# Post-attention layer norm of a transformer layer: four row chunks taken out of the next query block's projection and placed at the end of their own block

## Chip, cores and metric

The kernel runs on the 8 NeuronCores of one Trainium2 chip, every core with its own share of the rows and no exchange between cores. The metric is the device time of one execution, in microseconds (us), of the slowest core. Engines are written as the profile writes them: PE (TensorE matmul), ACT (ScalarE), DVE (VectorE), POOL (GpSimd), SP (SyncE, which here only issues DMAs; "SPq" in the rows).

## What is computed

One post-norm transformer layer on x of shape (4, 4096, 2048). The reference, cut to what matters:

```python
def _L0_attn_ref(x, ...):
    cq = _layernorm(x @ W_dq, q_ln_w, q_ln_b)          # 1024 wide
    Q, Qr = heads(cq @ W_uq), rope(heads(cq @ W_qr))   # 14 + 2 heads of 128
    ckv = _layernorm(x @ W_dkv, kv_ln_w, kv_ln_b)      # 1365 wide
    Kn, V = split(ckv @ W_ukv); Kr = rope(heads(x @ W_kr))
    scores = where(causal, q @ k.T / sqrt(128), -inf)
    return (softmax(scores) @ V) @ W_o.T
x1 = _layernorm(x + _L0_attn_ref(x, ...))
gate = silu((x1 @ w_gate) * s_gate); up = (x1 @ w_up) * s_up
out = _layernorm(x1 + ((gate * up) @ w_down) * s_down)
```

The change touches only when and how x1 is made from the attention output.

## The kernel before

A core takes one batch entry and every second group of 128 rows as queries: 2048 query rows against 4096 key rows. Five phases run one after the other with a barrier between them: `phase_wot` transposes W_o, `phase_a1` and `phase_a2` make the keys, values and their maxima and write them to DRAM, `phase_b` does queries, attention and x1, `phase_c` the feed-forward part and the second norm. Instructions of each engine run strictly in the order in which the Python code emits them; the DMAs that SP or POOL issue are instructions of these orders too, and a semaphore wait in front of one holds everything behind it on its engine. `Ctx.dma` (L102 to L114) adds a wait to every DMA that opens a group (`first=True`): all DMAs that were earlier counted on the same semaphore must have landed.

`phase_b` loops over four query blocks n = 0 to 3 of 512 rows. Per block:

1. Query stage. SP loads cosqT, sinqT and four chunks of 128 rows of x (`xa2`, 1 MB each, two buffers); DVE casts a chunk to `xb2` (L892), PE transposes it (`ib,xb` in the rows), ACT copies it to `xTq`. Then 128 matmuls with W_dq (`wstr,xTq`), whose 16 slices POOL streams through two buffers; a layer norm of four chunks (`ib,cqbf` are its transposes); then two halves (`oh`) of 64 matmuls with the query weights (`cqT,wstr`), streamed by POOL the same way; then two short norm matmuls (`junkQ,ones_cb`).
2. Attention over 16 heads. `emit_fills` has POOL load keys (`U<-kts`) and values (`U<-vrows`) of a head; `QT,U` are the score matmuls. The number of key tiles grows with n (8, 16, 24, 32 per head).
3. Output projection, 256 matmuls (`wotr,aoT`), with 32 slices of W_o issued by SP; ACT writes the result to `x1pre` (L1305).
4. x1 in four chunks s_ = 0 to 3 of 128 rows, `x1_chunk` (L1311 on): SP loads the rows of x again (`xqr`, "U<-xq", 1 MB), DVE adds (L1318), `ln_chain` (L280 on) alternates DVE and ACT, SP stores the result (`x1s`), then four times: PE transposes 4 tiles (`iff,U`), ACT casts them to `x1Tst` (L1342, two buffers), SP stores them with 4 DMAs (`x1ts`). The bank of these transposes is PSUM bank 7, with one gate.

The large buffer `U` holds keys, values, `x1pre` and `xqr` at overlapping places: keys and values of heads 0 and 1 lie where `x1pre` and `xqr` are. So `emit_fills` of the next block waits for all of x1 (`bendw`). Work that is deferred sits in the list `pend_x1`. In the kernel before, block n puts its four chunks and a closing function in this list; block n + 1 takes chunk 0 out after the transposes of its x rows, chunk 1 after its layer norm, chunk 2 between the two halves of the query projection, chunk 3 and the closing function after the second half. Block 3 has no next block: its four chunks follow its output projection directly.

The gates decide who waits: `g_x1f` (one for all chunks) counts a finished norm and is freed by the last cast of that chunk; DVE waits for it (`c.emit("vector", None, g_x1f.pw(), ())`) before it starts the norm of the next chunk.

Of the kernel before, what the change touches and what calls it, by code (L numbers as in the profile page):

```python
# [6 lines left out]
F32 = mybir.dt.float32  # L7
# [147 lines left out]
class Builder:  # L155
# [12 lines left out]
    def build(self):  # L168
# [40 lines left out]
        with contextlib.ExitStack() as stack:  # L209
            ctx = Ctx(nc, stack)  # L210
            self.ctx = ctx
            self.stack = stack
            sb = lambda n, sh, ty: stack.enter_context(nc.sbuf_tensor(n, sh, ty))
            self.ib = sb("ib", [128, 128], BF16)
            self.iff = sb("iff", [128, 128], F32)
            self.ones = sb("ones", [1, 128], F32)
            self.ones_cb = sb("ones_cb", [128, 1], BF16)
            self.krow = sb("krow", [1, 520], F32)
            self.kmxp = sb("kmxp", [1, NH * self.NKT], F32)
            self.stats = sb("stats", [128, 16], F32)  # L220
            self.lcol = sb("lcol", [128, 4], F32)
            self.rlc = sb("rlc", [128, 4], F32)
            self.rls = sb("rls", [1, 512], F32)
            self.junkA = sb("junkA", [128, D], F32)
            self.junkB = sb("junkB", [128, 512], F32)
            self.junkC = sb("junkC", [128, 512], F32)
            self.sgt_sb = sb("sgt_sb", [128, 64], F32)
            self.sut_sb = sb("sut_sb", [128, 64], F32)
            self.eps_sb = sb("eps_sb", [128, 1], F32)

            self.pq = [stack.enter_context(nc.psum_tensor(f"pq{i}", [128, 1024], F32))
                       for i in range(4)]
            self.pb = [self.pq[i // 2][:][:, (i % 2) * 512:(i % 2) * 512 + 512]
                       for i in range(8)]
            self.pg = [Gate(ctx, f"pb{i}") for i in range(8)]

            g_pre = Gate(ctx, "pre")
            for fi, (out_sb, srcd) in enumerate(
                    ((self.ib, self.identb), (self.iff, self.identf),
                     (self.sgt_sb, self.sgt), (self.sut_sb, self.sut))):  # L240
                ctx.dma("sync", out_sb[:], srcd, (), g_pre.pi(16), first=fi == 0)
            g_init = Gate(ctx, "init")
            ctx.emit("vector", (lambda h: h.memset(self.ones[:], 1.0)), (),
                     g_init.pi())
            ctx.emit("vector", (lambda h: h.memset(self.ones_cb[:], 1.0)), (),
                     g_init.pi())
            ctx.emit("vector", (lambda h: h.memset(self.eps_sb[:], EPS)), (),
                     g_init.pi())
            ctx.emit("tensor", None, list(g_pre.cw()) + list(g_init.cw()), ())
            ctx.emit("scalar", None, list(g_pre.cw()) + list(g_init.cw()), ())  # L250
            ctx.emit("vector", None, list(g_pre.cw()), ())

            for ph in (self.phase_wot, self.phase_a1, self.phase_a2,
                       self.phase_b, self.phase_c):
                ctx.push_scope()
                with contextlib.ExitStack() as pst:
                    self.phstack = pst
                    ph()
                ctx.barrier()
                ctx.pop_scope()  # L260

            ctx.emit("sync", None,
                     ((self.out_gate.s, self.out_gate.s.n),), ())

            with nc.Block() as block:
                ctx.replay(block)
# [526 lines left out]
    def phase_b(self):  # L793
        c = self.ctx
        nc = self.nc
        NQB = self.NQB
        sb = lambda n, sh, ty: self.phstack.enter_context(nc.sbuf_tensor(n, sh, ty))
# [60 lines left out]
        g_wot = [Gate(c, f"b.wot{i}") for i in range(2)]  # L858
        g_x1p = Gate(c, "b.x1p")
        g_xqr = [Gate(c, f"b.xqr{i}") for i in range(2)]  # L860
        g_x1f = Gate(c, "b.x1f")
        g_x1T = [Gate(c, f"b.x1T{i}") for i in range(2)]
        g_x1d = Gate(c, "b.x1d")
        g_lvs = Gate(c, "b.lvs")
        g_lsv = Gate(c, "b.lsv")
        g_x1lv = Gate(c, "b.x1lv")
        g_x1ls = Gate(c, "b.x1ls")
        bendw = []
        prev_aor = ()
        pend_x1 = []  # L870
        g_dcp = Gate(c, "b.dcp")
        g_icp = Gate(c, "b.icp")
        g_avp = Gate(c, "b.avp")
# [4 lines left out]
        for n in range(NQB):  # L878
# [33 lines left out]
                    if db == 3:  # L912
                        g_xb.freed(g_xTq)
            xtr = g_xTq.cw()
            if pend_x1:
                pend_x1.pop(0)()
            for dc in range(16):
                i = dc % 2
                c.dma("gpsimd", wstr[i][:],
# [22 lines left out]
            for ts in range(4):  # L942
# [12 lines left out]
                for db in range(2):  # L955
# [15 lines left out]
                    ptrb.freed(g_cqT)  # L971
                    if db == 1:
                        g_cqbf.freed(g_cqT)
            if pend_x1:
                pend_x1.pop(0)()
            cqtr = g_cqT.cw()
            for oh in range(2):
                for cqc in range(8):
# [23 lines left out]
                for ocl in range(8):  # L1002
# [12 lines left out]
                    else:  # L1015
# [25 lines left out]
                        g_qrf.freed(g_QT)  # L1041
                        if oc == 15:
                            g_rope.freed(g_QT)
                if oh == 0 and pend_x1:
                    pend_x1.pop(0)()
            qtread = g_QT.cw()

            while pend_x1:
                pend_x1.pop(0)()

            slots = [self.pg[0], self.pg[1], self.pg[2], self.pg[3],
                     self.pg[7]]
# [217 lines left out]
            for jh in range(2):  # L1270
# [27 lines left out]
                for s_ in range(4):  # L1298
                    for si in range(2):
# [8 lines left out]
                                if (jh == 0 and s_ == 0 and si == 0) else []),  # L1308
                               g_x1p.pi())
                        bk.freed(g_x1p)  # L1310
            def x1_chunk(s_, n=n, aor=aor):  # L1311
                i = s_ % 2
                c.dma("sync", xqr[i],
                      self.xq[n * 512 + s_ * 128: n * 512 + (s_ + 1) * 128, :],
                      list(g_xqr[i].pw()) + list(aor), g_xqr[i].pi(16))
# [3 lines left out]
                       list(g_xqr[i].cw()) + list(g_x1p.cw()), g_x1p.pi())  # L1319
                g_xqr[i].freed(g_x1p)  # L1320
                x1v = x1pre[:, s_ * D:(s_ + 1) * D]
                c.emit("vector", None, g_x1f.pw(), ())
                self.ln_chain(x1v, D, x1v,
                              g_x1lv, g_x1ls, g_x1f, pre_gate=g_x1p,
                              pre_ready=g_x1p.cw(), stats_base=10,
                              junk=junkA2)
                c.dma("sync",
                      self.x1s[n * 512 + s_ * 128: n * 512 + (s_ + 1) * 128, :],
                      x1v, g_x1f.cw(), g_x1d.pi(16))
                for db in range(4):  # L1330
                    si = db % 2
                    for k in range(4):
                        hc = db * 4 + k
                        w = []
                        if k == 0:
                            w = list(ptrb.pw()) + list(g_x1f.cw())
                        self.tr(self.pb[7][:, k * 128:(k + 1) * 128],
                                x1v[:, hc * 128:(hc + 1) * 128], self.iff[:],
                                w, ptrb.pi() if k == 3 else ())
# [4 lines left out]
                           g_x1T[si].pi())  # L1344
                    ptrb.freed(g_x1T[si])
                    if db == 3:
                        g_x1f.freed(g_x1T[si])
                    col = n * 512 + s_ * 128
                    for k in range(4):
                        hc = db * 4 + k  # L1350
# [3 lines left out]
                              g_x1T[si].cw() if k == 0 else (),  # L1354
                              g_x1d.pi(16), first=k == 0)
                    g_x1T[si].freed(g_x1d)

            def x1_fin():
                bendw.clear()
                bendw.extend(list(g_x1p.cw()) + list(g_x1f.cw()) +  # L1360
                             list(g_x1T[0].cw()) + list(g_x1T[1].cw()) +
                             list(g_x1d.cw()))

            pend_x1 = ([lambda s=s, f=x1_chunk: f(s) for s in range(4)] +
                       [x1_fin])
        while pend_x1:
            pend_x1.pop(0)()

    def phase_c(self):
        c = self.ctx  # L1370
# [287 lines left out]
```

How the kernel before makes its waits and increments, by code:

```python
                def body(h):  # L136
                    maxw = {}
                    for fn, waits, incs in ops:
                        for s, v in waits:
                            if maxw.get(id(s), -1) >= v:
                                continue
                            h.wait_ge(s.h, v)
                            maxw[id(s)] = v
                        if fn is None:
                            for s, amt in incs:
                                h.nop().then_inc(s.h, amt)
                            continue
                        ins = fn(h)
                        for s, amt in incs:
                            ins.then_inc(s.h, amt)
```

## Time and profile before

| what | value |
|---|---|
| timed runs, median (lowest to highest) of 3 | 8270.35 us (8186.68 to 8722.43) |
| the profiled execution, device time | 8167.23 us |
| its span, slowest core (core 7) | 8165.5 us |
| spans of the 8 cores | 8130.3 to 8165.5 us |
| granted PE clock, mean per core | 0.853 to 0.859 |
| busy share of the span: PE, ACT, DVE, POOL | 73%, 31%, 21%, 10% |
| phase_b on core 7, first to last | about 2012 to 5168 us |

The profiled execution is 19.5 us below the lowest timed run. Between its span and its device time lie 1.7 us. A busy share is a mean over five phases with different limits, and says little about one place; for this change the rows between the stages of phase_b matter. In a row of the windows view stand start and end of the stretch, its length, the busy time of PE, PE's weight loads, DVE, ACT and POOL with the number of instructions of each, the granted PE clock as a share of full speed, the busy share of the DMA engines, and GB/s.

### The profile page before, as it was taken

The page shows a single profiled execution, that of the slowest core. Times are in us where ns is not written, and L with a number is a line of the kernel's source. Part 1 is how long each engine was busy: PE and PEld are TensorE (multiplying, and loading weights), DVE is VectorE, ACT ScalarE, POOL GpSimd, SP SyncE. Part 2 cuts the span into 40 slices and gives each one's busy share as a digit, 9 for nine tenths or more (in the row PEclk, how much of TensorE's full clock was granted, in tenths as well). Part 3 has the DMA queues.
Part 4 walks back from the last instruction along what each step waited for, and adds up shares of the span by engine and source line. Part 5 has one row for each costly group of instructions (what it writes and reads, how often), then busy time and mean ns, then how long its engine had stood idle before and what let it go on. Part 6 is the DMA issues. An engine that isn't in the chain of part 4 may idle for free.

```text
span 8165.5 us, 76562 instructions; the slowest of 8 cores (8130.3 to 8165.5 us)
## 1 busy us (share of the span) xinstructions
PE 5992.9 (73%) x24816; PEld 2365.5 (29%) x24816; DVE 1747.3 (21%) x2859; ACT 2493.4 (31%) x4029; POOL 833.4 (10%) x1482
## 2 busy tenths in 40 slices
PE   1555658787486388468846896599999949999992
PEld 1222323233112112111211222244444424444441
DVE  0233322100131221211111111023222242232224
ACT  1223224311272274257514773211111111111111
POOL 1000000000000000000000000112121212121210
PEclk9877779898668678678967888799999979999996
DMA  4312131322213212322233212323232242232322
GB/s 107 74 60 63 39 79 65 79 71 92 47 35 104 65 47 64 88 71 55 60 91 79 62 52 74 114 63 90 66 83 73 69 148 77 63 89 66 83 73 77
DMA packets 411044, 603.61 MB, mean 74 GB/s; under 512 B 118952, under 2 KB 315002, under 8 KB 394020
## 3 DMA queue, kind: packets, MB, share of 16 engines
q0 software_dynamic: 213792, 344.37, 17.4%
q1 hardware_dynamic: 196868, 254.34, 9.5%
q8 instruction: 214, 3.51, 0.2%
q14 instruction: 170, 1.39, 0.1%
HBM read 461.87 MB, written 95.07 MB: 68 GB/s over the span
## 4 chain that ended last, share of the span: by engine, by line
PE 59%; DMA 17%; ACT 9%; DVE 8%; issue 5%; SPq 2%; POOL 1%; ACTq 0%; DVEq 0%; POOLq 0%
PE pq L272 58%; DMA wotr<-wots 2%; DMA vrows<-evst 2%; SPq L113 2%; DVE stats L289 2%; DMA wstr<-wqcat 2%; DMA wstr<-wdq 1%; DMA wots<-wost 1%; ACT U L1153 1%; DMA xf<-x1s 1%; DMA ckvts<-ckvTst 1%; PE pq L276 1%; DMA xa<-xkv 1%; ACT junkA L295 1%; DMA ckvT_sb<-ckvts 1%
## 5 line engine op out<-in xcount | busy, mean ns | idle before, releaser
L272 PE MATMUL pq<-x1T,gsl 128*128 128x512 bf16 x4096 | 930.2, 380 | 147.3 <-ACT gT L1459 108.3
L272 PE MATMUL pq<-dsl,fT 128*128 128x512 bf16 x4096 | 889.2, 379 | 50.2 <-DVE fT L1492 50.2
L272 PE MATMUL pq<-x1T,usl 128*128 128x512 bf16 x4096 | 925.8, 379 | 0.0
L1153 ACT ACTIVATE U<-pq,nch_sb 128x512 bf16<-128x512 f32 x1280 | 853.2, 686 | 216.0 <-PE pq L272 208.4
L1536 DVE TENSOR_TENSOR acc<-pq,acc 128x512 f32<-128x512 f32 x960 | 596.3, 684 | 303.4 <-PE pq L272 303.4
L272 PE MATMUL pq<-U 128*128 128x512 bf16 x1280 | 552.0, 431 | 141.1 <-ACT U L1153 109.2
L1459 ACT ACTIVATE gT<-pq,sgt_sb 128x512 bf16<-128x512 f32 x256 | 175.9, 687 | 1528.8 <-PE pq L272 1526.3
L272 PEld LDWEIGHTS pq<-x1T,gsl 128*128 128x128 bf16 x4096 | 401.6, 98 | 634.3 <-issue 154.0
L272 PE MATMUL pq<-QT,U 128*128 128x512 bf16 x1280 | 557.2, 437 | 17.2 <-DMA U<-kts 17.2
L272 PEld LDWEIGHTS pq<-dsl,fT 128*128 128x128 bf16 x4096 | 400.5, 98 | 538.9 <-issue 65.1
L272 PEld LDWEIGHTS pq<-x1T,usl 128*128 128x128 bf16 x4096 | 400.8, 98 | 483.3
L272 PE MATMUL pq<-U,ones_cb 128*1 128x512 bf16 x1280 | 537.8, 420 | 0.0
L113 POOL DMA_DIRECT2D gsl<-wg x512 | 329.6, 644 | 1930.7 <-PE pq L272 1666.4
L1492 DVE TENSOR_TENSOR fT<-gT,uT 128x512 bf16<-128x512 bf16 x256 | 109.0, 426 | 1729.2 <-ACT uT L1483 1729.2
L272 PE MATMUL pq<-wuk_sb,ckvT_sb 128*128 128x512 bf16 (+1 forms) x1408 | 329.0, 399 | 109.1 <-DMA ckvT_sb<-ckvts 109.1
L1483 ACT ACTIVATE uT<-pq,sut_sb 128x512 bf16<-128x512 f32 x256 | 175.9, 687 | 680.6 <-PE pq L272 680.6
L272 PE MATMUL pq<-ckvT_sb,wuk_sb 128*128 128x512 bf16 (+1 forms) x1232 | 301.5, 396 | 108.4 <-DMA ckvT_sb<-ckvts 63.2
L272 PE MATMUL pq<-wdkv_sb,xT 128*128 128x512 bf16 (+1 forms) x1536 | 343.7, 389 | 33.7 <-DMA wkr_sb<-wkr 26.6
L1165 DVE TENSOR_TENSOR U<-U 128x512 bf16<-128x512 bf16 x512 | 217.8, 426 | 673.9 <-ACT U L1153 671.3
L113 POOL DMA_DIRECT2D usl<-wu x512 | 333.1, 651 | 112.4 <-PE pq L272 90.2
L272 PE MATMUL pq<-wotr,aoT 128*128 128x512 bf16 x1024 | 253.2, 396 | 84.4 <-DMA wotr<-wots 75.4
L272 PEld LDWEIGHTS pq<-U,ones_cb 128*1 128x1 bf16 x1280 | 101.2, 79 | 637.2 <-issue 637.2
(137 smaller groups left out, 4484.4 us busy)
## 6 DMA issues: line engine op xcount, KB each, us to landing
gsl<-wg POOLq DMA_DIRECT2D x512, 128.0 KB, 2.5
usl<-wu POOLq DMA_DIRECT2D x512, 128.0 KB, 2.5
dsl<-wd POOLq DMA_DIRECT2D x128, 512.0 KB, 4.9
xa<-xkv SPq DMA_DIRECT2D x32, 1024.0 KB
wotr<-wots SPq DMA_DIRECT2D x128, 256.0 KB, 2.7
ckvT_sb<-ckvts SPq DMA_DIRECT2D x160, 128.0 KB
vrows<-evst SPq DMA_DIRECT2D x128, 128.0 KB, 1.7
wstr<-wdq POOLq DMA_DIRECT2D x64, 256.0 KB, 3.6
```

Of the source, the lines that this page charges most:

```text
L113: self.emit(eng, (lambda h, o=out, i=in_: h.dma_start(out=o, in_=i)), waits, incs)
L272: h.matmul(o, a, b, start=s1, stop=s2)), waits, incs)
L276: (lambda h, o=pview, i=inp, d=ident: h.transpose(o, i, d)),
L289: h.reduce_sum(o, i, axis=AX.X)),
L295: h.activation(out=o, in_=i, func=AF.Square, bias=b, scale=1.0, accum_out=a)),
L1153: h.activation(out=o, in_=i, func=AF.Exp, bias=bb, scale=1.0)),
L1165: h.tensor_mul(o, a, m)), mw, pt.pi())
L1459: h.activation(out=o, in_=i, func=AF.Silu, scale=sc)),
L1483: h.activation(out=o, in_=i, func=AF.Copy, scale=sc)),
L1492: h.tensor_mul(o, a, b)),
L1536: h.tensor_add(o, i, o)),
```

## The change

`pend_x1` goes. `x1_chunk` becomes the body of a loop `for s_ in range(4)` that directly follows the output projection of every block; the closing function becomes plain code behind it. Three gates are doubled and indexed by the parity of the chunk (`g_x1f` becomes `g_x1fs[i]`, `g_x1lv` and `g_x1ls` likewise), with separate columns of `stats` for each parity.

```diff
-            self.stats = sb("stats", [128, 16], F32)
+            self.stats = sb("stats", [128, 24], F32)
...
-        g_x1f = Gate(c, "b.x1f")
+        g_x1fs = [Gate(c, f"b.x1f{i}") for i in range(2)]
...
-        g_x1lv = Gate(c, "b.x1lv")
-        g_x1ls = Gate(c, "b.x1ls")
+        g_x1lv = [Gate(c, f"b.x1lv{i}") for i in range(2)]
+        g_x1ls = [Gate(c, f"b.x1ls{i}") for i in range(2)]
...
             xtr = g_xTq.cw()
-            if pend_x1:
-                pend_x1.pop(0)()
...
-            if pend_x1:
-                pend_x1.pop(0)()
             cqtr = g_cqT.cw()
...
-                if oh == 0 and pend_x1:
-                    pend_x1.pop(0)()
             qtread = g_QT.cw()
-
-            while pend_x1:
-                pend_x1.pop(0)()
...
-            def x1_chunk(s_, n=n, aor=aor):
+            for s_ in range(4):
                 i = s_ % 2
+                gf = g_x1fs[i]
...
-                c.emit("vector", None, g_x1f.pw(), ())
+                c.emit("vector", None, gf.pw(), ())
                 self.ln_chain(x1v, D, x1v,
-                              g_x1lv, g_x1ls, g_x1f, pre_gate=g_x1p,
-                              pre_ready=g_x1p.cw(), stats_base=10,
+                              g_x1lv[i], g_x1ls[i], gf, pre_gate=g_x1p,
+                              pre_ready=g_x1p.cw(), stats_base=10 + 5 * i,
                               junk=junkA2)
...
-            def x1_fin():
-                bendw.clear()
...
-            pend_x1 = ([lambda s=s, f=x1_chunk: f(s) for s in range(4)] +
-                       [x1_fin])
-        while pend_x1:
-            pend_x1.pop(0)()
+            bendw.clear()
...
```

On PE, from the end of block 0 into the query stage of block 1 (the same piece stands at the two later block ends; `iff,U` are the transposes of x1, 16 per chunk, the other names are in the list above):

```order
 L272 MATMUL pq<-wotr,aoT 128x512 x256
+L276 MATMUL pq<-iff,U 128x128 x64
 L276 MATMUL pq<-ib,xb 128x128 x64
-L276 MATMUL pq<-iff,U 128x128 x16
 L272 MATMUL pq<-wstr,xTq 128x512 x128
 L276 MATMUL pq<-ib,cqbf 128x128 x32
-L276 MATMUL pq<-iff,U 128x128 x16
-L272 MATMUL pq<-cqT,wstr 128x512 x64
-L276 MATMUL pq<-iff,U 128x128 x16
-L272 MATMUL pq<-cqT,wstr 128x512 x64
-L276 MATMUL pq<-iff,U 128x128 x16
+L272 MATMUL pq<-cqT,wstr 128x512 x128
```

All 64 transposes of x1 now stand ahead of the next block's first transpose, and the query stage of blocks 1 to 3 reads as that of block 0 always did.

On SP, at the same place, the first rows of the difference ("U<-xq" is the load of xqr, "x1s" and "x1ts" are the stores of a chunk):

```order
 L113 DMA xa_1<-xq 128x2048
 L113 DMA wotr<-wots 128x1024 x32
+L113 DMA U<-xq 128x2048
+L113 DMA x1s<-U 128x2048
+L113 DMA x1ts<-x1Tst 128x128 x16
+L113 DMA U<-xq 128x2048
+L113 DMA x1s<-U 128x2048
+L113 DMA x1ts<-x1Tst 128x128 x16
+L113 DMA U<-xq 128x2048
```

The four groups of load, store and 16 stores have moved ahead of the next block's cosqT, sinqT and xa loads. Within them the order is the old one: the load of a chunk stands behind all stores of the chunk before it. POOL's order is the same in both kernels.

## Rows read from the trace of the kernel before

**Rows 1.** The page, part 4: the chain that ended last, by engine

```profile
PE 59%; DMA 17%; ACT 9%; DVE 8%; issue 5%; SPq 2%; POOL 1%; ACTq 0%; DVEq 0%; POOLq 0%
```

**Rows 2.** Windows, core 7: query stages of blocks 0 to 3, end of block 3

```profile
2030.60:2230.40 199.80, 90.37 (x358) 35.72 (x358) 28.78 (x37) 37.66 (x71) 18.77 (x34) 0.69 0.33 58
2558.10:2834.00 275.90, 109.07 (x423) 48.35 (x424) 53.48 (x57) 57.72 (x101) 19.25 (x34) 0.66 0.36 80
3281.70:3558.60 276.90, 108.83 (x422) 48.67 (x422) 53.48 (x57) 57.72 (x101) 19.79 (x34) 0.67 0.35 81
4118.40:4391.30 272.90, 106.47 (x422) 47.58 (x423) 53.48 (x57) 57.78 (x101) 20.32 (x34) 0.67 0.36 82
5047.90:5200.10 152.20, 17.40 (x64) 11.47 (x65) 24.97 (x20) 22.79 (x35) 19.05 (x36) 0.51 0.43 132
```

**Rows 3.** Timeline, PE, core 7, block 1: start, duration, work, [idle before, releaser]

```profile
2558.12 0.59 PE L276 MATMUL pq<-ib,xb 128*128 128x128 bf16 x4 [5.78 <-DVE xb L892]
...
2583.22 0.58 PE L276 MATMUL pq<-ib,xb 128*128 128x128 bf16 x4 [0.82 <-ACT xTq L909]
...
2598.51 4.61 PE L272 MATMUL pq<-wstr,xTq 128*128 128x512 bf16 x16
...
2759.11 4.53 PE L272 MATMUL pq<-cqT,wstr 128*128 128x512 bf16 x16
...
2788.73 1.89 PE L272 MATMUL pq<-cqT,wstr 128*128 128x512 bf16 x8 [1.27 <-DMA wstr<-wqcat]
...
2833.96 1.01 PE L272 MATMUL pq<-QT,U 128*128 128x512 bf16 x2 [5.35 <-DMA U<-kts]
```

**Rows 4.** Timeline, PE, core 7, block 0: second half of the projection, first scores

```profile
2186.23 1.89 PE L272 MATMUL pq<-cqT,wstr 128*128 128x512 bf16 x8 [1.85 <-DMA wstr<-wqcat]
...
2210.25 2.48 PE L272 MATMUL pq<-cqT,wstr 128*128 128x512 bf16 x8 [2.65 <-DMA wstr<-wqcat]
...
2230.42 1.04 PE L272 MATMUL pq<-QT,U 128*128 128x512 bf16 x2
```

**Rows 5.** Timeline, PE, core 7: first transposes of blocks 2 and 3

```profile
3281.68 0.59 PE L276 MATMUL pq<-ib,xb 128*128 128x128 bf16 x4 [6.96 <-DVE xb L892]
...
4118.37 0.59 PE L276 MATMUL pq<-ib,xb 128*128 128x128 bf16 x4 [3.41 <-DVE xb L892]
```

**Rows 6.** Timeline, core 7, all engines: the four chunks at the end of block 3

```profile
5043.96 0.33 SPq L113 DMA_DIRECT2D U<-xq  x1
5045.99 1.89 PE L272 MATMUL pq<-wotr,aoT 128*128 128x512 bf16 x8 [1.04 <-DMA wotr<-wots]
...
5071.82 0.59 ACT L1342 CAST x1Tst<-pq 128x512 bf16<-128x512 f32 x1 [2.41 <-DMA x1ts<-x1Tst]
5076.83 0.33 SPq L113 DMA_DIRECT2D U<-xq  x1
5082.03 2.29 DVE L1318 TENSOR_TENSOR U<-U 128x2048 f32<-128x2048 f32 x1 [20.24 <-DMA U<-xq]
...
5091.53 0.32 SPq L113 DMA_DIRECT2D x1s<-U  x1
...
5106.45 0.33 SPq L113 DMA_DIRECT2D U<-xq  x1
...
5156.40 11.63 SPq L113 DMA_DIRECT2D x1ts<-x1Tst  x16
```

**Rows 7.** Timeline, SP, core 7: first loads of block 1's query stage

```profile
2546.67 0.33 SPq L113 DMA_DIRECT2D U<-cosqT  x1
```

**Rows 8.** Tile xq: time from issue to landing of its 1 MB loads

```profile
DMA to landing us min/median/max: 4.8/7.6/17.0
```

**Rows 9.** Windows, core 0: block 0's first transpose to first score matmul

```profile
2024.20:2214.90 190.70, 79.06 (x358) 33.18 (x359) 28.79 (x37) 37.67 (x71) 18.84 (x34) 0.78 0.34 61
```

**Rows 10.** Windows, core 2: the same stage

```profile
2030.40:2234.30 203.90, 88.66 (x353) 36.48 (x359) 28.79 (x37) 37.66 (x71) 18.83 (x34) 0.73 0.32 57
```

**Rows 11.** Timeline, POOL, core 7, block 0: first key load

```profile
2206.03 0.55 POOL L113 DMA_DIRECT2D U<-kts  x1
```

More of the change, by code:

```diff
@@ L865, in phase_b @@
         g_lsv = Gate(c, "b.lsv")
-        g_x1lv = Gate(c, "b.x1lv")
-        g_x1ls = Gate(c, "b.x1ls")
+        g_x1lv = [Gate(c, f"b.x1lv{i}") for i in range(2)]
+        g_x1ls = [Gate(c, f"b.x1ls{i}") for i in range(2)]
         bendw = []
         prev_aor = ()
-        pend_x1 = []
         g_dcp = Gate(c, "b.dcp")
@@ L1328, in x1_chunk @@
                       self.x1s[n * 512 + s_ * 128: n * 512 + (s_ + 1) * 128, :],
-                      x1v, g_x1f.cw(), g_x1d.pi(16))
+                      x1v, gf.cw(), g_x1d.pi(16))
                 for db in range(4):
@@ L1335, in x1_chunk @@
                         if k == 0:
-                            w = list(ptrb.pw()) + list(g_x1f.cw())
+                            w = list(ptrb.pw()) + list(gf.cw())
                         self.tr(self.pb[7][:, k * 128:(k + 1) * 128],
@@ L1346, in x1_chunk @@
                     if db == 3:
-                        g_x1f.freed(g_x1T[si])
+                        gf.freed(g_x1T[si])
                     col = n * 512 + s_ * 128
@@ L1356, in x1_chunk @@
                     g_x1T[si].freed(g_x1d)
-            def x1_fin():
-                bendw.clear()
-                bendw.extend(list(g_x1p.cw()) + list(g_x1f.cw()) +
-                             list(g_x1T[0].cw()) + list(g_x1T[1].cw()) +
-                             list(g_x1d.cw()))
-            pend_x1 = ([lambda s=s, f=x1_chunk: f(s) for s in range(4)] +
-                       [x1_fin])
-        while pend_x1:
-            pend_x1.pop(0)()
+            bendw.clear()
+            bendw.extend(list(g_x1p.cw()) + list(g_x1fs[0].cw()) +
+                         list(g_x1fs[1].cw()) +
+                         list(g_x1T[0].cw()) + list(g_x1T[1].cw()) +
+                         list(g_x1d.cw()))
     def phase_c(self):
```

## Prediction

> **What bounds the kernel at these places.** I read the views in this order: the chain that ended last, the windows over the stages of phase_b, and then the timelines at the edges of these windows. The chain is mostly PE [rows 1], so what counts is how long PE is kept from going on, and not how busy the other engines are. The change touches four places, the ends of blocks 0 to 3, and the three query stages that follow the first three of them. Everything else (the other phases, the attention of a head) has the same instructions in the same order.
>
> The windows show two things [rows 2]. First, the query stage of block 0, into which no chunk of x1 was ever put, takes 199.8 us from its first transpose to its first score matmul, and those of blocks 1 to 3, with four chunks in each, take 275.9, 276.9 and 272.9 us. DVE and ACT are busy for under a quarter of them, so no engine is full: the chunks lengthen the stage because PE stands in line behind each. Second, at the end of block 3, where the four chunks stand alone, PE is busy for 17.4 of 152.2 us. A chunk is a chain of a load, DVE, ACT, DVE, PE, ACT and stores, with no work beside it. So the question is one of exchange: what a chunk costs inside the query stage, against what it costs alone.
>
> **What the query stages give back.** PE's instructions in blocks 1 to 3 become those of block 0, in the same order, so block 0 is the direct measure. On core 7 it takes 199.8 us; on core 0 it takes 190.7 us [rows 9], on core 2 203.9 us [rows 10]. The mean of the three is 198.1 us, and I take that. The gain is (275.9 + 276.9 + 272.9) - 3 x 198.1 = 825.7 - 594.3 = 231.4 us, or 77.1 us for a block. Its bounds are 253.6 us (3 x 190.7) and 214.0 us (3 x 203.9).
>
> It can be seen in the pieces where this comes from. Chunk 0 stands between the last transpose of x, which ends at 2583.80, and the first matmul with W_dq at 2598.51: 14.7 us [rows 3]. After chunk 3 the stage waits once more: from the end of the last projection matmul (2788.73 + 1.89 = 2790.62) to the first score matmul at 2833.96 are 43.3 us, of which the last 5.35 us are the wait for the keys [rows 3]. In block 0 the same stretch, from 2210.25 + 2.48 = 2212.73 to 2230.42, is 17.7 us [rows 4]. There POOL issues the keys at 2206.03, long before they are needed [rows 11]; with x1 finished early, the wait of the fills for `bendw` is already met in blocks 1 to 3 too. This wait is thus part of the 77.1 us.
>
> **What the block ends cost.** Block 3 of the kernel before is the direct measure here, since it already has the new form. The last output projection matmul ends at 5045.99 + 1.89 = 5047.88. SP has issued the last of the stores of x1 at 5156.40 + 11.63 = 5168.03 [rows 6]. That is 120.2 us. Only then does SP come to cosqT, sinqT and xa of the next block, which before it issued while the output projection was still running. From the issue of cosqT at 2546.67 [rows 7] to the first transpose at 2558.12 [rows 3] block 1 took 11.45 us. So in the changed kernel the first transpose comes 120.2 + 0.1 + 11.4 = 131.7 us after the last projection matmul. Before, PE idled for only 5.8 us ahead of it in block 1 [rows 3], 7.0 and 3.4 us in blocks 2 and 3 [rows 5], 16.1 us in all (5.78 + 6.96 + 3.41 = 16.15). The cost is 3 x 131.7 - 16.1 = 379.0 us.
>
> The uncertain part is the landing of the first xa. The loads of x took 4.8 to 17.0 us [rows 8]. With 1 us of issue ahead and 1.5 us of cast and start behind, that is 7.3 to 19.5 us in place of 11.4, so 366.6 to 403.3 us for the cost. I take 11.4 because this row has the same cosqT, sinqT and xa together.
>
> **What the doubled gates give.** Nothing, in my sum. In the time of chunk 0 of block 3, the last cast ends at 5071.82 + 0.59 = 5072.41. This is what frees the single gate on which DVE waits before the next norm. But DVE starts the add of chunk 1 only at 5082.03, after 20.24 us of idle time that the load of x ended, and SP issued that load at 5076.83, behind the 16 stores [rows 6]. The old gate was thus open 9.6 us before DVE could have used it. SP's order inside the chunks is unchanged, so the pace stays 5106.45 - 5076.83 = 29.6 us for a chunk [rows 6], and the end of block 3 costs what it did: nothing is gained or lost there.
>
> The Trainium skill has a rule that speaks for less weight on this queue: in "DMA: Bandwidth & Descriptors", section "Rules for kernel authors", spreading DMAs over several issuing engines "only saves sequencer issue time". By this rule alone SP's place in the sum would be its issue times, well under 1 us for a load, and the 20 us of DVE idle time would not be there. The rows say otherwise for a queue whose instructions wait.
>
> The same skill, in "TensorE: Matmul & The Clock Gate", section "Loop structure matters more than you think", has matmuls after an idle stretch start at half rate. By it four holes fewer per block would return clock. The row here that bears on it: after chunk 2, 16 matmuls take 4.53 us where 8 at full pace take 1.89 us, so 0.75 us are lost [rows 3]. Twelve such holes are 9 us, which block 0's length already contains, as far as they close at all: its granted clock is 0.69 against 0.66 and 0.67 [rows 2].
>
> **Sum.** The profiled execution took 8167.23 us. Its path gets 379.0 us more at three block ends and 231.4 us less in three query stages, so 147.6 us more: 8314.8 us, or 1.8%. By the bounds the net is from 366.6 - 253.6 = 113 us to 403.3 - 214.0 = 189 us. The timed runs stand higher than the profiled one: their lowest is 8186.68 us, 19.5 us above, and their median 8270.35 us, 103 us above. The lowest is nearest to an undisturbed run, and I put the forecast on it: 8186.68 + 147.6 = 8334 us.
>
> **Rivals.**
> 1. Slower by over 2%: the query stages do not come down to block 0's length. What speaks for it: keys and values of block 3 are four times as large as block 0's, and POOL issues them close behind the last weight slices, so the second half may stay at the 31.5 us of block 1 (2759.11 to 2790.62 [rows 3]) and not come to the 26.5 us of block 0 (2186.23 to 2212.73 [rows 4]). Together with an xa landing 5.5 us later than I took, that is 3 x (5.0 + 5.5) = 31.5 us more, net 179 us: 8346 us on the profiled scale, 8366 us on mine, 2.2%. Against it: POOL's order puts the weight slices first, and the stores of x1ts, which lay beside the second half before, are gone.
> 2. Not slower: the doubled gates let a chunk run under the stores of the one before. The place is the load of x on SP, the price the stretch from the store of x1 at 5091.53 to the next load at 5106.45, 14.9 us [rows 6], for three chunks in each of four blocks: 12 x 14.9 = 179 us back, net -31 us, 8155 us. It decides from the point at which the load of a chunk is issued ahead of the stores of its predecessor. The order of SP shows that it isn't, and DVE's 20.24 us of waiting were for that load.
> 3. Much cheaper: block 0's stage on core 0 is the rule and the xa loads land in 5 us, since nothing else is in flight. That is the lower bound of the sum, net 113 us: 8300 us. It is the same verdict as my forecast and inside its range.
>
> **How the numbers follow.** A measurement of this kernel tells about 2% from no change, 164 us on 8187. My forecast and rival 3, both slower by less than that, have 0.69 together (0.55 and 0.14). Rival 1 and whatever else adds more than 16 us to my sum have 0.27. Rival 2 has 0.04; by its own sum it is 0.4% faster, which still counts as no change, and I give 0.01 of it to faster by over 2%. So: faster 0.01, within 2% 0.72, slower by over 2% 0.27. The range: at the low end the lower bound on the profiled scale, 8167.23 + 113 = 8280 us; at the high end the upper bound on the median of the timed runs, 8270.35 + 189 = 8459, rounded in to 8450 us, since not both extremes are likely at once.
>
> **What would show it.** Right: on PE about 130 us between the last `wotr,aoT` matmul and the first `ib,xb` transposes at three places, with the granted clock there near the 0.51 of [rows 2], the lower of the two levels (1.2 GHz); query stages of blocks 1 to 3 near 198 us; the first score matmuls of blocks 1 to 3 without a wait for keys; DVE still idle for 20 us per chunk before L1318's add, ended by the load of x; a distance of some 152 us between the last `wotr,aoT` matmul of block 3 and phase_c's first matmul, as before. Wrong: chunks that follow one another faster than every 29 us (rival 2), or query stages that stay above 205 us (rival 1), or a changed length of the attention or of phase_c, for which I have nothing in the sum.

## Result and profile after

The changed kernel is slower by 1.3%: the ratio to the kernel before is 1.0132, with a 95% interval of 1.0085 to 1.018. The medians over all times, 8318.39 us after and 8333.44 us before (10 each), don't show this. In some executions the cores of one die (0 to 3 or 4 to 7) or of both show a lower granted clock and take some per cent longer (in the profiled execution of the changed kernel cores 0 to 3, at about 0.80 against 0.85), so the ratio is of executions without that, and mean spans, rows and stage lengths from here on are of dies, or of cores and stretches, that don't show it. The lowest times are 8290.0 and 8174.5 us, 115.5 us apart. On 8187 us the ratio is 108 us (70 to 147); forecast were 147.6 us.

The 108 us are too few. The ratio 1.0132 comes out of the mean of six times after, 8308.0 us (8290.0 to 8325.18), over the mean of five before, 8199.4 us, and one of those five is 8270.35 us, 84 us above the next (the spans of its cores aren't on record). Without it the mean before is 8181.7 us and the difference 126 us, or 1.5%. The spans of the cores say the same: their mean is 8279 us after and 8154 us before (over 19 and 26 dies of all executions on record, with a standard deviation of 8 and 11 us), 125 us apart. In the profiled executions the median span of cores 4 to 7 is 8268.8 us after and 8153.1 us before, 115.7 us apart.

First the windows of core 7 over the same five stages as in [rows 2], and as the last row the end of block 0:

```profile
2031.60:2231.50 199.90, 87.76 (x358) 35.41 (x358) 28.79 (x37) 37.66 (x71) 18.75 (x34) 0.74 0.34 58
2685.10:2880.70 195.60, 82.64 (x358) 33.77 (x358) 28.78 (x37) 37.66 (x71) 19.25 (x34) 0.76 0.37 65
3446.20:3645.70 199.50, 86.76 (x358) 35.37 (x358) 28.79 (x37) 37.67 (x71) 19.79 (x34) 0.74 0.38 69
4314.60:4511.80 197.20, 83.48 (x359) 33.95 (x360) 28.79 (x37) 37.73 (x71) 20.33 (x34) 0.75 0.39 75
5166.50:5316.70 150.20, 17.39 (x64) 11.46 (x65) 24.98 (x20) 22.80 (x35) 19.05 (x36) 0.51 0.43 131
2556.00:2685.00 129.00, 17.40 (x64) 11.45 (x64) 26.20 (x21) 22.80 (x35) 0.00 (x0) 0.51 0.29 94
```

The query stages of blocks 1 to 3 have come down from 275.9, 276.9 and 272.9 us to the length of block 0's. Their PE instructions are its 358 again, and the granted clock rose from 0.66 or 0.67 to 0.74 to 0.76. The end of block 3 kept its length. So did what the forecast left out of its sum: attention and output projection of the four blocks together take 1966 us against 1963 before, and the part from phase_c's first matmul to the end 2964 us against 2963.

The other side of the exchange is the end of block 0. SP, DVE and PE, from the last slices of the output projection to block 1's first transpose:

```profile
2551.49 0.33 SPq L113 DMA_DIRECT2D U<-xq  x1
2554.11 1.89 PE L272 MATMUL pq<-wotr,aoT 128*128 128x512 bf16 x8 [1.45 <-DMA wotr<-wots]
2569.49 0.32 SPq L113 DMA_DIRECT2D x1s<-U  x1
2573.48 12.25 SPq L113 DMA_DIRECT2D x1ts<-x1Tst  x16
2585.84 0.36 SPq L113 DMA_DIRECT2D U<-xq  x1
2590.99 2.29 DVE L1309 TENSOR_TENSOR U<-U 128x2048 f32<-128x2048 f32 x1 [21.59 <-DMA U<-xq]
...
2664.45 10.71 SPq L113 DMA_DIRECT2D x1ts<-x1Tst  x16
2675.31 0.33 SPq L113 DMA_DIRECT2D U<-cosqT  x1
2683.59 1.23 DVE L891 CAST xb<-xa 128x2048 bf16<-128x2048 f32 x1 [23.46 <-DMA xa<-xq]
2685.07 0.58 PE L276 MATMUL pq<-ib,xb 128*128 128x128 bf16 x4 [15.85 <-DVE xb L891]
```

From the last projection matmul (2554.11 + 1.89 = 2556.00) to the first transpose (2685.07) are 129.1 us, where the kernel before had 5.8 us. SP is the thread: the load of chunk 1 is issued at 2585.84, right when the 16 stores of chunk 0 are out, and DVE starts 5 us later; xa comes last of all. The same stretch in the list of waits, of core 7 from 2550 to 2690 (engine and what it works on, what it waits for, us in total, times, longest):

```profile
PE pq L276 <- DVE U L306: 78.2, 4, 22.3
...
DVE U L1309 <- DMA U<-xq: 62.2, 3, 21.6
...
DVE xb L891 <- DMA xa<-xq: 23.5, 1, 23.5
```

PE waits four times for a norm; DVE, which makes it, waits three times for x and once for xa, 85.7 of 129 us. And one round of the chain of waits, of chunk 1 (start, duration, link):

```profile
2569.49 3.87 DMA x1s<-U
2574.79 1.58 DMA x1ts<-x1Tst
...
2580.79 3.09 DMA x1ts<-x1Tst
2585.84 5.06 DMA U<-xq
2590.99 2.30 DVE U L1309
...
2599.07 1.35 DVE U L306
2600.50 3.86 DMA x1s<-U
```

A chunk is 31.0 us (2569.49 to 2600.50), and half of it, 15.2 us in the five pieces of DMA of this chain, is transfers of SP's queue, which come one after the other. Two of these links were expected, the load of x and the small stores. The third is not in the forecast's account of a chunk: the landing of the store x1s, 3.9 us, on which the first x1ts store of the same chunk waits.

### The profile page after: what moved, and what is told of

Read it like the earlier page. It is cut to its first block, busy times and chain, and to the rows that moved or that the text cites. A ratio compares the mean times of both kernels' runs of the same rounds, so it can differ in the third digit from the quotient of the medians.

```text
span 8819.8 us, 76588 instructions; the slowest of 8 cores (8257.3 to 8819.8 us)
## 1 busy us (share of the span) xinstructions
PE 6502.7 (74%) x24816; PEld 2478.0 (28%) x24816; DVE 1747.8 (20%) x2859; ACT 2495.0 (28%) x4029; POOL 833.0 (9%) x1482
## 4 chain that ended last, share of the span: by engine, by line
PE 61%; DMA 15%; ACT 8%; DVE 7%; issue 5%; SPq 2%; POOL 0%; ACTq 0%; DVEq 0%; POOLq 0%
PE pq L272 60%; SPq L113 2%; DMA wotr<-wots 2%; DVE stats L289 2%; DMA wstr<-wqcat 1%; DMA vrows<-evst 1%; ACT U L1143 1%; DMA wots<-wost 1%; DMA wstr<-wdq 1%; DMA ckvts<-ckvTst 1%; DMA xf<-x1s 1%; PE pq L276 1%; DMA xa<-xkv 1%; DMA x1ts<-x1Tst 1%; ACT junkA L295 1%
## 5 line engine op out<-in xcount | busy, mean ns | idle before, releaser
L272 PE MATMUL pq<-x1T,gsl 128*128 128x512 bf16 x4096 | 1111.0, 434 | 137.3 <-ACT gT L1444 99.7
L272 PE MATMUL pq<-dsl,fT 128*128 128x512 bf16 x4096 | 1071.3, 434 | 50.1 <-DVE fT L1477 50.1
L272 PE MATMUL pq<-x1T,usl 128*128 128x512 bf16 x4096 | 1107.6, 433 | 0.0
L272 PEld LDWEIGHTS pq<-x1T,gsl 128*128 128x128 bf16 x4096 | 443.4, 108 | 761.0 <-issue 731.6
L272 PEld LDWEIGHTS pq<-dsl,fT 128*128 128x128 bf16 x4096 | 442.5, 108 | 678.9 <-issue 653.1
L272 PEld LDWEIGHTS pq<-x1T,usl 128*128 128x128 bf16 x4096 | 442.6, 108 | 620.5 <-issue 589.2
L276 PE MATMUL pq<-iff,U 128*128 128x128 f32 x256 | 69.6, 427 | 383.1 <-DVE U L306 308.4
```

The source lines that it names most:

```text
L272: h.matmul(o, a, b, start=s1, stop=s2)), waits, incs)
L276: (lambda h, o=pview, i=inp, d=ident: h.transpose(o, i, d)),
```

## Experiments

The verdicts rest on stage lengths, and the table at the end of this section sets their sum beside the mean spans. The lowest times of the kernel before, timed beside these kernels, are 8163.51 us (the first four kernels), 8171.65 us (the next four) and 8173.19 us (the second sets and the last kernel). Stage lengths without a core's number are means over two cores, 1 and 4 or 3 and 5. A *block end* is from the last `wotr,aoT` matmul to the next block's first transpose, the *query stage* from there to the first score matmul, the *tail* from block 3's last `wotr,aoT` matmul to phase_c's first matmul. Means over cores 4 to 7 of the changed kernel: block ends 128.6, 128.4, 127.5 us, query stages 197.5, 196.1, 195.0, tail 149.2. Of the kernel before: block ends 5.9, 6.8, 4.9 and tail 151.2 on the same cores, query stages 274.1, 275.1, 273.9 over all eight (mean 274.4); over all eight the block ends are 5.9 on the mean and the tail 150.9.

### Single gates

```
-g_x1fs = [Gate(c, f"b.x1f{i}") for i in range(2)]
+g_x1fs = [Gate(c, "b.x1f")] * 2        # g_x1lv, g_x1ls, stats_base=10 likewise
```

> The changed kernel with one gate instead of two for the finished norm and for the two norm chains (placement alone). Theory A (the order of SP sets the pace of a chunk, the doubled gates give nothing): the time of the changed kernel, so a ratio of about 1.013 to the kernel before; in the trace of an undisturbed core 29.7 us from one load of x to the next at a block end, 128 us from the last output projection matmul to the next block's first transpose, 149 us at the end of block 3. Theory B (the doubled gates already let chunks overlap a little): a pace over 31 us and a ratio of 1.015 or more.

Measured: block ends 130.1, 131.3, 127.6 us (core 1) and 128.3, 128.8, 127.5 (core 4), tail 149.1; lowest time 8315.27 us. SP and PE, core 1, end of block 0:

```profile
2532.92 1.89 PE L272 MATMUL pq<-wotr,aoT 128*128 128x512 bf16 x8 [0.53 <-DMA wotr<-wots]
2564.23 0.36 SPq L113 DMA_DIRECT2D U<-xq  x1
2594.93 0.33 SPq L113 DMA_DIRECT2D U<-xq  x1
2624.66 0.33 SPq L113 DMA_DIRECT2D U<-xq  x1
2664.88 0.59 PE L276 MATMUL pq<-ib,xb 128*128 128x128 bf16 x4 [16.21 <-DVE xb L891]
```

The loads follow one another every 30 us, as with two gates, and the mean spans, 8286 and 8279 us, differ by less than the spans of one kernel scatter. In the changed kernel the second gate does nothing.

### Loads of x ahead, with two gates and with one

```
+xq_load(0)
+xq_load(1)
 for s_ in range(4):
-    c.dma("sync", xqr[i], ...)
     ...                                # DVE's add
     g_xqr[i].freed(g_x1p)
+    if s_ in (0, 1): xq_load(s_ + 2)
```

> The changed kernel with the loads of x (xqr) of chunks 0 and 1 issued before the first chunk, and that of chunk s + 2 right after the add of chunk s, so ahead of the stores of chunk s. Theory A (SP's order held the next chunk's load behind 16 stores): the pace falls from 29.7 us to what ACT, DVE, PE and the stores need in a row from the square to the last cast, about 15.2 us, so 3 x 14.5 = 43.5 us less at each of four block ends, 174 us in all: ratio to before 1.013 - 0.021 = 0.992. Block ends 85 us instead of 128 us. Theory B (the stores of x1 or the contention of the DMA engines set the pace): a pace of 25 us or more, ratio above 1.005.

> Loads ahead as in the run before this one, but with single gates. Theory A: now the single gate is what holds the sum of the next chunk (2.3 us, with its neighbours 3.0 us) behind the last cast, so a pace of 18.2 us instead of 15.2 us, and a time 36 us above the run with loads ahead and doubled gates (ratio to before 0.996). Theory B (gates never matter, the stores pace everything): the same time as with doubled gates.

Measured with two gates: block ends 92.2, 91.4, 90.8 us (core 4) and 93.8, 92.5, 90.2 (core 1), tail 113.0; lowest 8273.03 us (on cores 6 and 7 phase_c takes some 120 us longer than on most others). With one: 94.3, 93.5, 94.4 (core 3) and 94.7, 93.1, 94.6 (core 1), tail 115.0; lowest 8160.11 us. So the place of the loads on SP was worth 36 us at each of four ends, and the second gate next to nothing: about 2 us in each stage and nothing in the mean spans (8146 us with two gates, 8140 with one, 8154 in the kernel before). The expected 85 us with two gates were missed. SP, ACT and DVE of that kernel, core 1, show what came late instead:

```profile
2565.74 0.32 SPq L113 DMA_DIRECT2D x1s<-U  x1
2573.83 12.34 SPq L113 DMA_DIRECT2D x1ts<-x1Tst  x16
2587.43 0.32 SPq L113 DMA_DIRECT2D x1s<-U  x1
```

```profile
2576.79 0.59 ACT L1340 CAST x1Tst<-pq 128x512 bf16<-128x512 f32 x1 [10.07 <-DMA x1ts<-x1Tst]
2582.89 0.16 DVE L302 RECIPROCAL stats<-stats 128x1 f32<-128x1 f32 x1 [15.12 <-ACT stats L299]
```

The norm of chunk 1 is done early, thanks to the second gate, and its x1s goes out at 2565.74. But the first x1ts waits until 2573.83, 8.1 us, because x1s and x1ts count on one semaphore (`g_x1d`), and ACT waits 10.07 us for its stage buffer behind that. ACT's part of the next norm stands behind this cast in ACT's order, so DVE, which the second gate lets begin the norm of chunk 2 early, then waits 15.12 us for ACT. With one gate the wait lies one step earlier, on DVE:

```profile
2565.86 2.29 DVE L289 TENSOR_REDUCE stats<-U 128x1 f32<-128x2048 f32 x1 [10.53 <-ACT x1Tst L1340]
```

### The rows of the next block ahead

After the load of chunk 0, SP issues the next block's first two xa loads; otherwise as the changed kernel.

```
+if s_ == 0 and n + 1 < NQB:
+    xa_load(n + 1, 0)
+    xa_load(n + 1, 1)
```

> The changed kernel with the first two loads xa of the next block issued right behind the load of x of chunk 0, so ahead of all stores of x1. Theory A (15.8 us of PE's idle time between the last transpose of x1 and the first of the next block are SP's place for xa and its landing): this gap falls to about 1 us, 3 x 14.5 = 43 us less than the changed kernel, ratio to before 1.008. Theory B (the 2 MB of xa delay the store and load of the chunks by as much): the pace of the first chunks grows by 5 us or more and the ratio stays at 1.011 or above.

Measured: block ends 115.3, 114.9, 113.8 us (core 4) and 116.1, 114.1, 113.5 (core 1), tail 149.2; lowest 8262.14 us. PE, core 1:

```profile
2645.86 0.58 PE L276 MATMUL pq<-ib,xb 128*128 128x128 bf16 x4 [2.13 <-ACT x1Tst L1341]
```

The first transpose no longer waits 15.85 us for the cast of xa but 2.13 us for the last cast of x1. These 14 us are what the landing of xa behind SP's queue costs. The chunks aren't delayed by the 2 MB ahead of them: the loads of x stay 34.6, 30.6 and 29.7 us apart, in the changed kernel 34.4, 29.8 and 29.8.

### The store x1s on a semaphore of its own

The kernel with loads ahead and two gates, and:

```
-    x1v, gf.cw(), g_x1d.pi(16))
+    x1v, gf.cw(), g_x1w.pi(16))         # g_x1w: new
```

> Loads ahead and doubled gates, and the store of x1 (x1s) counted on a semaphore of its own, so that the first of the 16 stores x1ts no longer waits for its landing. With loads ahead the block end is 92 us, not the 85 us that were expected, and SP waits 4 to 8 us between x1s and the first x1ts. Theory C (this wait, not the stores themselves, is what ate the gain of the doubled gates): the block end falls to about 84 us (three waits of 3 us less), the end of block 3 from 113 to about 105 us. Theory D (the landing of the 16 stores paces the chunks): no change, 91 us or more.

Measured: block ends 82.1, 83.2, 81.0 us (core 4) and 82.8, 82.3, 80.9 (core 1), tail 105.3 and 102.3. The ratio to the kernel before is 0.9931 (0.9873 to 0.999). SP, core 1:

```profile
2553.88 0.33 SPq L113 DMA_DIRECT2D x1s<-U  x1
2555.78 12.51 SPq L113 DMA_DIRECT2D x1ts<-x1Tst  x16
...
2568.92 0.32 SPq L113 DMA_DIRECT2D x1s<-U  x1
2569.54 17.45 SPq L113 DMA_DIRECT2D x1ts<-x1Tst  x16
```

From x1s to the first x1ts are now 1.9 and 0.6 us, before 4.0 and 8.1. That is about 10 us for an end (9 to 11 on these cores), and the wait found above was the right one. Whether the second gate is worth more once this wait is gone wasn't run.

### One chunk at the end, three deferred

The kernel before, with chunk 0 at its own block's end and chunks 1 to 3 in the first three places of the next query stage.

```
+x1_chunk(0)
 pend_x1 = ([lambda s=s, f=x1_chunk: f(s)
-            for s in range(4)] + [x1_fin])
+            for s in range(1, 4)] + [x1_fin])
```

> The kernel before with chunk 0 run at the end of its own block; chunks 1, 2, 3 are deferred to the three first slots of the next query stage. Theory A (a chunk costs one pace of SP alone, and the hole that its slot has inside): the block end grows from 5.9 to about 39 us (29 us for one chunk, 10 us for xa), the query stage falls from 275 us to about 249 us because the slot after the second half (43.7 us) falls to 17.7 us, net +7 us for each of three block ends, 21 us in all. The other three chunks would then cost 12 us each, which adds up to the 43.7 us per block measured for all four. Theory B (the cost is one for the whole group, in the lost prefetch of xa): the one chunk already costs 30 us net.

Measured on cores 0 to 3: block ends 39.9, 38.6, 38.7 us (mean 39.1), query stages 247.5, 248.5, 246.0 (mean 247.3), tail 150.5. The lowest time is 8694.84 us; the mean span is 8159 us, 4 us above the kernel before, where the stages give 18 (the mean is over three dies only, and the distance stays unexplained). PE of block 1's last stretch, core 1:

```profile
2928.43 6.22 PE L272 MATMUL pq<-cqT,wstr 128*128 128x512 bf16 x16 [4.88 <-DMA wstr<-wqcat]
2945.59 0.58 PE L272 MATMUL pq<-junkQ,ones_cb 128*1 128x512 bf16 x1 [10.94 <-ACT junkQ L1077]
...
2952.25 1.03 PE L272 MATMUL pq<-QT,U 128*128 128x512 bf16 x2
```

The stretch from the last projection matmul to the first scores is 17.6 us (2934.65 to 2952.25), with no wait for keys; with chunk 3 in it, it was 43.3. So the four chunks were no equal loads inside the stage. The last place, with the wait for the keys behind it, cost 27.1 us of the 78 (274.4 - 247.3), the other three 17.0 each on the mean ((78.2 - 27.1) / 3), and alone at the end a chunk costs 33.2 us (39.1 - 5.9). So one chunk moved to the end costs 6.1 us net, near the 7 us of theory A, and the other three (122.3 - 33.2 against 78.2 - 27.1) 38.0 us together.

### The same placement, done fast

The placement of the changed kernel, with both sets of loads ahead, x1s on its own semaphore, a semaphore for each stage buffer, and:

```
-for k in range(4):
-    c.dma("sync", self.x1ts[hc*128:(hc+1)*128, col:col+128],
-          x1Tst[si][:, k*128:(k+1)*128], ...)
+c.dma("sync", self.x1ts[db*512:(db+1)*512, col:col+128]
+          .rearrange("(k p) t -> p k t", k=4), x1Tst[db]..., g_x1e[db])
-x1Tst: 2 buffers, transposes in PSUM bank 7
+x1Tst: 4 buffers, transposes in banks 6 and 7 in turn
```

> The placement of the changed kernel (all four chunks at their own block's end), but nothing of it waits for SP: loads of x and of xa ahead, x1s on its own semaphore, the four stores of a group made one DMA, four buffers x1Tst and two PSUM banks for the transposes. Theory A (the chunk's chain of ACT, DVE and PE is then the pace, about 10 us): block end 51 us instead of 128, end of block 3 about 88 us instead of 149, query stages at 196 us; against the kernel before 3 x (45 - 78.6) - 62 = -163 us, ratio 0.98. Theory B (the transfers themselves need the time): a block end above 70 us and a ratio of 0.99 or more.

> The fast version at the block's own end once more, for its time. In its trace block ends are 46.6 us, query stages 196.2 us, the end of block 3 79.1 us: 3 x (40.7 - 78.2) - 71.8 = -184 us against before, so a ratio of 0.977. The distance to the split deferred version should be 27 us.

Measured: block ends 46.5, 46.6, 46.7 us, query stages 197.2, 195.5, 195.8, tail 79.1, and in the second set the same within 4 us. The lowest times are 8103.89 us in the first set and 8015.67 us in the second, 157.5 us or 1.9% below its kernel before; the mean spans are 182 us or 2.2% apart, where -184 us were expected. PE, core 1:

```profile
2562.80 3.86 PE L272 MATMUL pq<-wotr,aoT 128*128 128x512 bf16 x16 [1.31 <-DMA wotr<-wots]
2580.22 3.85 PE L276 MATMUL pq<-iff,U 128*128 128x128 f32 x16 [13.55 <-DVE U L306]
2589.56 3.71 PE L276 MATMUL pq<-iff,U 128*128 128x128 f32 x16 [5.49 <-DVE U L306]
...
2608.23 3.90 PE L276 MATMUL pq<-iff,U 128*128 128x128 f32 x16 [5.43 <-DVE U L306]
2613.22 0.58 PE L276 MATMUL pq<-ib,xb 128*128 128x128 bf16 x4 [1.09 <-ACT x1Tst L1352]
```

The pace of a chunk is 9.3 us in place of 30, and every wait of PE for a chunk is now for the norm itself: nothing in SP's queue is left on the path.

### Deferred, but split

The norms apart from the transposes: norms of chunks 0 and 1 under the W_dq matmuls of the next query stage, 2 and 3 under the projection's first half; transposes and stores of 0 and 1 after the query's norm, of 2 and 3 between the halves. Stores and banks as in the fast kernel; block 3 as there.

```
 xtr = g_xTq.cw()
+xl(0); xl(1); xn(0); xn(1)            # loads, norms
...
+xt(0); xt(1); xn(2); xn(3)            # transposes, norms
 cqtr = g_cqT.cw()
...
+    if oh == 0: xt(2); xt(3); xfin()
```

> Deferred again, but split: the norms of chunks 0 and 1 run on DVE and ACT under the W_dq matmuls, those of 2 and 3 under the first half of the projection; only the transposes and stores stand in PE's way, chunks 0 and 1 after the query norm, 2 and 3 between the halves, with the faster stores and banks of the run before. Theory A (what a chunk costs inside the stage is PE's wait for DVE and ACT, which can be hidden): holes of about 11 us at the two slots, query stages of about 218 us instead of 275, block ends 6 us, end of block 3 about 88 us; against before 3 x (-57) - 62 = -233 us, ratio 0.971. Theory B (DVE and ACT work under the matmuls slows the query stage through the DMAs or ACT's order): query stages above 240 us.

> The split deferred version once more, for its time: its first timed runs were all disturbed. In its trace block ends are 6.1 us, query stages 227.3 us and the end of block 3 80.7 us, against 5.9, 274.4 and 150.9 us before: 3 x (0.2 - 47.1) - 70.2 = -211 us, so a ratio of 0.974 to the kernel before. A rival: what the trace of phase_b gives is partly lost elsewhere, ratio above 0.985.

Measured: block ends 6.1 us, query stages 227.0, 227.0, 227.9, tail 80.7; second set 6.5, 6.0, 5.6, then 225.8, 228.3, 227.2, and 80.0. The lowest times are 8403.18 us in the first set and 7978.72 us in the second, 2.4% under its before; in the second set's profile cores 4 to 7 span 7909 to 7948 us against 8140 to 8165 before, and the mean spans are 207 us or 2.5% apart, where -211 us were expected. This is the fastest kernel here, 25 us under the fast one at the block's end by the mean spans (27 expected). The query stage was expected at 218: the 128 matmuls with W_dq take 61 us, with the loads, norms and large stores (x1s) of x1 beside them, against 51 us in the changed kernel, where nothing of x1 lies beside them, and 54.4 us in the kernel before. PE, core 5, after the query's norm:

```profile
2671.94 6.48 PE L276 MATMUL pq<-iff,U 128*128 128x128 f32 x28
2678.58 0.63 PE L276 MATMUL pq<-iff,U 128*128 128x128 f32 x4 [0.16 <-ACT x1Tst L1364]
2679.05 3.62 PE L272 MATMUL pq<-cqT,wstr 128*128 128x512 bf16 x16
```

Two chunks take 7.1 us of PE's line (2671.94 to 2679.05).

### The split with the old stores

The same with the old stores: bank 7 alone, two `x1Tst`, four DMAs for a group on the semaphore shared with x1s.

> The split deferred version with the old stores: one PSUM bank, two x1Tst buffers, four DMAs per group, all on the semaphore that x1s counts on too. Theory A (both matter: with the norms hidden, the stores pace the transposes): holes at the two slots of about 8.7 + 11 = 20 us each instead of 7 us, query stages of about 253 us, the end of block 3 as with loads ahead, 113 us. Theory B (only the split matters): query stages of 230 us as with the fast stores.

Measured: query stages 254.9, 253.8, 252.9 us, block ends 6.3, tail 114.1; cores 0 to 3 span 8046 to 8076 us, the lowest time is 8342.33 us, and the mean span is 94 us under the kernel before. PE and ACT, core 3, the same place, first and last of its eight groups of transposes, a cast between them and what follows:

```profile
2689.64 1.09 PE L276 MATMUL pq<-iff,U 128*128 128x128 f32 x4 [0.93 <-ACT cqT L971]
...
2703.39 0.58 ACT L1364 CAST x1Tst<-pq 128x512 bf16<-128x512 f32 x1 [2.40 <-DMA x1ts<-x1Tst]
...
2707.74 1.09 PE L276 MATMUL pq<-iff,U 128*128 128x128 f32 x4 [2.53 <-ACT x1Tst L1364]
2708.62 3.62 PE L272 MATMUL pq<-cqT,wstr 128*128 128x512 bf16 x8
```

The hole for two chunks is 19.0 us (2689.64 to 2708.62) in place of 7.1. From the fifth cast on ACT waits 2.2 to 3.0 us for a store to free its buffer, and PE waits for ACT. So of the 47 us that the split with fast stores takes off a query stage (274.4 to 227.3), 20.5 come from the split together with its loads ahead and doubled gates, which the kernel before hasn't, and 26.6 from stores, their semaphores, buffers and banks together. The fast stores in an unsplit deferral weren't run.

### All kernels beside the kernel before

The second column is the sum of the changes of three block ends, three query stages and the tail, as means over the cores of the profiled executions whose attention took its usual time; the third is the change of the mean span over all executions. Both in us.

| kernel | stages | mean span |
|---|---|---|
| changed kernel | +131 | +125 (1.5%) |
| single gates | +139 | +131 (1.6%) |
| loads ahead, two gates | -14 | -8 (0.1%) |
| loads ahead, one gate | -4 | -15 (0.2%) |
| rows of the next block ahead | +90 | +87 (1.1%) |
| x1s on its own semaphore | -48 | -46 (0.6%) |
| one chunk at the end | +18 | +4 (0.1%) |
| same placement, fast | -185 | -182 (2.2%) |
| deferred, split, fast | -207 | -207 (2.5%) |
| deferred, split, old stores | -95 | -94 (1.1%) |

The two columns agree within 14 us, so what a stage gained or lost was neither lost nor gained again elsewhere.

## Why the prediction was right, and where its sizes were off

The direction and both halves of the exchange came as forecast; the sum was too high. A forecast block had +126.3 - 77.1 = 49.2 us. Measured on cores 4 to 7 are +122.3 (128.2 less 5.9) and -78.2 (274.4 less 196.2), 44.1 us. Three of these and -1.7 at the tail (149.2 less 150.9) make 131 us in the trace, and the mean spans and the times without the outlier say 125 and 126 us. Of the 17 us that the sum had too many, about 10 are the three block ends, 3 the query stages, 2 the gaps before and 2 the tail. In absolute terms the forecast was 8334 us, and the six times of the changed kernel are 8290 to 8325 us.

- **Query stages**: the step that block 0 is the measure held. It was taken as 198.1 us from three cores, and measured 196.2; the stages before were read on core 7 at 275.2, the mean over the cores is 274.4. The last stretch came as predicted: in the changed kernel POOL issues the first keys of block 1 at 2857.48, 23 us ahead of the first scores, and PE doesn't wait for them.

```profile
2857.48 0.53 POOL L113 DMA_DIRECT2D U<-kts  x1 [0.34 <-issue]
...
2880.72 1.03 PE L272 MATMUL pq<-QT,U 128*128 128x512 bf16 x2
```

- **Block ends**: 131.7 us were forecast, 128.2 measured. On core 7, where the forecast was read, it is 129.1 us. SP is through 119.2 us after the last projection matmul (2664.45 + 10.71 = 2675.16 less 2556.00), forecast 120.2. The mis-sized term is the start of xa, 11.45 us forecast from [rows 7, 3], where cosqT, sinqT and xa were loaded beside wotr slices; with nothing beside them they take 9.8 us (2675.31 to 2685.07). It was inside its bounds of 7.3 to 19.5 us.
- **Doubled gates**: nothing, as forecast, and the kernel with single gates shows it. The gates couldn't show anything as long as the load stood behind the stores. The two kernels with loads ahead show that they hardly do without that either: DVE then waits for ACT in place of the gate.
- **Clock**: the forecast put it inside block 0's length. The holes at the block ends, in which PE is busy for 17.4 of 129.0 us, show a granted clock of 0.51, the lower of the two levels (1.2 GHz) for nearly all of the time, and the query stages behind them came up by 0.07 to 0.10. That part of the gain is in the 78 us.
- **Rival 1** (slower by over 2%: stages above 205 us, late xa) fell on both of its conditions, 196 and 9.8 us.
- **Rival 2** (not slower) fell as placed: the load is issued behind the stores. Its point of decision was right, since with the loads moved ahead the same placement comes to the old time (8160.11 us, single gates, against 8163.51; mean spans 8 to 15 us below), and with x1s on its own semaphore below it. Its price was not: it had 14.9 us for a chunk, 45 for an end; measured are 36, and about 10 more when the landing of x1s is taken out. And it put the gain down to the doubled gates, where the place of the load alone gives it.
- **Rival 3** (net 113 us) lies 12 us below the 125 us of the mean spans, the forecast 23 us above, and the trace's 131 about halfway between the two. Its reasons held in part: xa was quick (9.8, it had 7.3), and the stage wasn't core 0's 190.7.

The forecast put the net on the lowest of the runs shown, and that level held: 8186.68 us there, 8174.5 in the later runs.

The Trainium skill, "DMA: Bandwidth & Descriptors", section "Rules for kernel authors", also has the advice to issue a DMA early and wait on its semaphore late. The kernels with loads ahead agree, with 36 us and 14 us for a block end. The same table of the Trainium skill has transfers under 64 KB as mostly overhead. Here a chunk took 30 us, with loads ahead 18.5 and with x1s on its own semaphore 15.4 (means of three on core 1), and with the 32 KB stores joined by fours to 128 KB, more buffers and a second bank 9.3. Which part of this the size of the transfer alone has wasn't run.

The description of the kernel before is wrong in one point: keys and values of heads 0 and 1 share their place in `U` with `x1pre` alone, not with `xqr`. No number hangs on it.

## What to carry to other kernels

Price a moved block of work by two places in the same trace, one where it stands alone and one where it is absent; here both were there (the end of block 3, the query stage of block 0), and the sum came within 20 us of the trace. Work that looks free because its engines are idle isn't, when it hangs on a queue that takes its entries in order: look first at what stands behind what on that queue, and at which transfers share a semaphore. And before work is moved, shorten its own chain: with the loads ahead and the stores joined either placement beats both kernels, by 2.2% at the end and 2.5% deferred and split (mean spans), where the placement alone cost 1.5%. Once the chain is short, its place decides over 25 us.

## What the runs showed that was not expected

- A store whose landing nobody needs cost 4.0 to 8.1 us a chunk, because the next store on the same semaphore waited for it. Its own semaphore gave about 10 us for a block end.
- PE's transposes of two chunks (32 tiles, f32) take 7.1 us in a row with two banks, four buffers and joined stores, and 19.0 us with one bank, two buffers and the old stores. In between PE stands still until ACT has cast each group, and ACT until a store has freed a buffer.
- The matmuls with W_dq take 61 us with the norms and loads of x1 beside them and 51 without. On core 5 the slices of W_dq in block 1 land 4.0 us after their issue at the median and 8.8 at most, against 3.6 and 4.9 in the changed kernel, and PE waits 21.9 us for them against 16.8. That speaks for transfers that delay one another; no run separates them from the work of DVE and ACT.
- With all loads and stores off the path the tail came down from 149.2 to 79.1 us, where 88 were expected.
